# The add of the row sums of heads 0 to 15 put on GpSimd, and the list of steps laid anew

**Profiler page.** How to read it: one execution, slowest core, us unless ns; L and a number is a source line. 1 busy time by engine, 2 the same in 40 slices (tenths; PEclk the granted TensorE clock), 3 DMA queues, 4 the chain that set the end, 5 groups by cost and what they waited for, 6 DMA issues and landing times.

```text
span 287.4 us, 7259 instructions; the slowest of 8 cores (285.2 to 287.4 us)
## 1 busy us (share of the span) xinstructions
PE 277.8 (97%) x2850; PEld 243.1 (85%) x2850; DVE 185.4 (65%) x572; ACT 135.6 (47%) x306; POOL 54.2 (19%) x105
## 2 busy tenths in 40 slices
PE   7999999999999999999999999999999999899997
PEld 4799997669999889889999889889888988787875
DVE  3648688651459798644397879553689885027733
ACT  2456416744322666833323776643131385345650
POOL 1804910000283000000490000002470001040000
DMA  6995846697464204834472415115481002651001
GB/s 156 293 314 127 197 55 182 168 254 164 109 153 126 64 4 105 198 83 99 107 179 48 150 35 119 43 44 117 102 204 42 4 24 41 145 130 36 2 5 40
DMA packets 21764, 32.10 MB, mean 112 GB/s; under 512 B 5564, under 2 KB 17306, under 8 KB 21723
## 3 DMA queue, kind: packets, MB, share of 16 engines
q1 hardware_dynamic: 17154, 22.66, 30.7%
q0 software_dynamic: 3552, 7.83, 12.3%
q10 hardware_dynamic: 1024, 1.15, 1.4%
HBM read 11.93 MB, written 0.57 MB: 44 GB/s over the span
## 4 chain that ended last, share of the span: by engine, by line
PE 71%; DMA 15%; ACT 6%; DVE 5%; issue 2%; SPq 1%; POOL 0%; ACTq 0%; DVEq 0%
PE ring_banks L1001 38%; PE outputs_pair L1154 9%; PE ring_banks L1131 8%; PE ring_banks L1115 8%; PE ring_banks L1011 4%; DMA prob<-in_w_v_ip_dram 4%; DMA w_whole<-in_w_v_ip_dram 3%; DMA prob<-in_w_k_text_dram 3%; ACT prob L603 2%; DMA q_st<-max_rows 2%; DMA out_dram<-x_mid 2%; PE outputs_pair L1115 2%; PE ring_banks L1262 2%; DVE row_max L792 2%; DMA k_st<-k_lo 1%
## 5 line engine op out<-in xcount | busy, mean ns | idle before, releaser
L1001 PE MATMUL ring_banks<-w_hi,ctx_hi 128*125 128x320 f32 (+1 forms) x128 | 41.7, 325 | 0.5 <-ACT val L523 0.2
L1131 PE MATMUL ring_banks<-q_st,k_st 103*125 103x224 f32 x240 | 39.9, 285 | 0.5 <-DMA q_st<-max_rows 0.2
L809 DVE TENSOR_TENSOR prob<-ring_banks,semT 125x448 f32<-125x448 f32 x60 | 34.4, 619 | 8.8 <-PE ring_banks L1131 8.0
L1001 PE MATMUL ring_banks<-w_hi,ctx_lo 128*125 128x320 f32 (+1 forms) x128 | 39.6, 309 | 0.0
L1001 PE MATMUL ring_banks<-w_lo,ctx_hi 128*125 128x320 f32 (+1 forms) x128 | 39.6, 309 | 0.0
L1154 PE MATMUL outputs_pair<-prob,val 125*17 125x112 f32 x1280 | 37.4, 260 | 1.0 <-ACT prob L603 0.6
L603 ACT ACTIVATE prob<-prob 125x448 f32<-125x448 f32 x60 | 32.8, 577 | 11.8 <-DVE prob L809 11.4
L1115 PE MATMUL ring_banks<-k_st,q_st 96*112 96x376 f32 (+1 forms) x130 | 36.8, 354 | 1.5 <-ACT max_rows L523 0.4
L1131 PEld LDWEIGHTS ring_banks<-q_st,k_st 103*125 103x125 f32 x240 | 33.3, 188 | 4.8 <-issue 2.9
L797 DVE CUSTOM_DVE_ANT_0 ring_banks<-ring_banks,sem_f 112x298 f32<-112x298 f32 x80 | 37.3, 466 | 0.0
L1154 PEld LDWEIGHTS outputs_pair<-prob,val 125*17 125x17 f32 x1280 | 28.6, 97 | 7.4 <-ACT prob L603 3.0
(11 more groups left out here) (141 smaller groups left out, 485.4 us busy)
## 6 DMA issues: line engine op xcount, KB each, us to landing
ctx_in<-in_ctxT_dram SPq DMA_DIRECT2D x4, 752.0 KB, 6.3
k_st<-k_hi POOLq DMA_DIRECT2D x16, 141.0 KB, 2.8
k_st<-k_hi SPq DMA_DIRECT2D x16, 141.0 KB, 3.0
q_st<-q_hi SPq DMA_DIRECT2D x24, 84.0 KB, 2.2
k_st<-k_hi POOLq DMA_DIRECT2D x16, 94.0 KB, 2.4
k_st<-k_hi SPq DMA_DIRECT2D x16, 94.0 KB, 2.2
q_st<-q_hi SPq DMA_DIRECT2D x24, 56.0 KB, 2.3
wq<-in_Wq_dram SPq DMA_DIRECT2D x2, 576.0 KB, 12.2
```

Of the source, the lines that this page charges most:

```text
L809: nc.vector.tensor_tensor(prob[0:CT, n % 2, c * GROUP_W:(c + 1) * GROUP_W].rearrange("p (h s) -> p h s", h=4), bank(b, "exp", 0, g, c)[0:C ...
L1001: last = nc.tensor.matmul(dst, *terms[t], start=(t == 0), stop=(t == n - 1))
L1131: last = nc.tensor.matmul(t[0:CT, r * PAIR_W:r * PAIR_W + PAIR_W], k_st[place][0:K_EXP, p, c * CT:c * CT + CT], q_st[place][0:K_EXP, p, :] ...
```

**Starting point.**

| | before |
|---|---|
| median of 3 runs | 290.72 us (289.93 to 291.55) |
| profiled execution, its own time | 289.22 us |
| span of its slowest core | 287.4 us (all cores 285.2 to 287.4) |
| TensorE matmul busy | 277.8 us (97%) |
| VectorE busy | 185.4 us (65%) |
| ScalarE busy | 135.6 us (47%) |
| GpSimd busy | 54.2 us (19%) |
| granted TensorE clock | 1.0 on all cores |

**Task.**

```python
# layer 0; layer 1 is alike, with a mask on the image part and without the spatial mask
text_out = softmax(q_h @ k_h.T * scale) @ v_h                   # [S, C] after the heads are merged
ip_out = softmax(scores + SEM_SCALE * sem) * spatial_mask @ ip_v_h
hs = text_out + IP_SCALE * ip_out
out = hs @ Wout + bout
out = out + residual
```

**Change tried.** VectorE keeps the add of heads 16 to 19 (64 columns). The add of heads 0 to 15 (256 columns) is made by GpSimd, as soon as `oT` 1 has been scaled. `hsT` waits for both. The first two waits of the new function keep GpSimd's semaphore counts in step; the last one makes it wait for its own add.

```diff
@@ VectorE, after the third piece
                     dve.wait_ge(*freed(b, *step))
-                    for part, dst in zip(hs2, (hs[:, 0:MOST * DH], hs[:, MOST * DH:C])):
-                        last = nc.vector.tensor_tensor(dst, dst, part, ALU.add)
-                    last.then_inc(hs_done, 1)
+                    few = hs[:, MOST * DH:C]
+                    nc.vector.tensor_tensor(few, few, hs2[1], ALU.add).then_inc(hs_done, 1)
@@ GpSimd
+            def sum_of_most(b, lay):
+
+                pool.wait_ge(keys_seen, steps_so_far(b, ("oT", lay, 2), ("k", 0, KC - 1)))
+                if steps_so_far(b, ("oT", lay, 2), ("kip",)) > 0:
+                    pool.wait_ge(ip_k_done, steps_so_far(b, ("oT", lay, 2), ("kip",)))
+                pool.wait_ge(*freed(b, "oT", lay, 1))
+                most = hs[:, 0:MOST * DH]
+                nc.gpsimd.tensor_tensor(most, most, hs2[0], ALU.add).then_inc(hs_most_done, 1)
+                pool.wait_ge(hs_most_done, turn_of[b, lay] + 1)
+
             def step_of_pool(b, step):
+                if step[0] == "oT" and step[2] == 2:
+                    sum_of_most(b, step[1])
@@ TensorE
                 elif kind == "hsT":
                     pe.wait_ge(hs_done, turn_of[b, step[1]] + 1)
+                    pe.wait_ge(hs_most_done, turn_of[b, step[1]] + 1)
                     rows_transposed(b, step, hs)
```

The whole list of steps is another one; the same steps stand in it, at other places. Two stretches around a sum, before and after:

```diff
-1.mT.0.1 0.oT.1.0 1.exp.0.1.0 1.exp.0.1.1 1.ks.0.1 1.v.1.0 1.exp.0.1.2 0.oT.1.1 0.oT.1.2 1.exp.0.2.0 1.ks.1.1 1.exp.0.2.1 2.next 1.exp.0.2.2 1.pv.0.0
+0.oT.1.0 1.exp.0.0.2 1.exp.0.1.0 1.exp.0.1.1 1.v.1.0 1.exp.0.1.2 0.oT.1.1 1.kip 0.oT.1.2 1.exp.0.2.0 1.exp.0.2.1 1.ks.1.1 1.exp.0.2.2 1.pv.0.0
...
-3.exp.1.4.1 3.exp.1.4.2 2.hsT.1 3.pv.1.3 3.pv.1.4 3.oT.1.0 3.oT.1.1 3.oT.1.2 2.out.1 3.hsT.1 2.store.1 3.store.1 3.out.1 2.fill.7.324
+3.exp.1.3.1 3.exp.1.3.2 3.pv.1.2 3.exp.1.4.0 3.exp.1.4.1 3.exp.1.4.2 2.hsT.1 3.pv.1.3 3.pv.1.4 3.oT.1.0 3.oT.1.1 3.oT.1.2 2.out.1 3.hsT.1 3.out.1
+2.store.1 3.store.1 2.fill.7.324
```

More of the change, by code:

```diff
@@ L53 @@
 ORDER = """
[L54 to L65, removed]
@@ L66 @@
-1.max.0.16 0.pv.1.2 1.mT.0.0 1.max.0.17 0.exp.1.3.1 0.exp.1.3.2 1.max.0.18 1.semT.0 1.ks.1.2 1.ks.1.3 1.max.0.19 1.max.0.12 0.exp.1.4.0 0.qs.1.1
-0.exp.1.4.1 1.max.0.13 1.extra 0.exp.1.4.2 1.ks.0.3 1.max.0.14 1.ks.0.0 0.pv.1.3 1.max.0.15 1.ks.0.2 1.exp.0.0.0 1.exp.0.0.1 1.exp.0.0.2 0.pv.1.4
-1.mT.0.1 0.oT.1.0 1.exp.0.1.0 1.exp.0.1.1 1.ks.0.1 1.v.1.0 1.exp.0.1.2 0.oT.1.1 0.oT.1.2 1.exp.0.2.0 1.ks.1.1 1.exp.0.2.1 2.next 1.exp.0.2.2 1.pv.0.0
-1.pv.0.1 1.begin.v.1.1 1.exp.0.3.0 1.v.1.1 0.hsT.1 1.masked 1.exp.0.3.1 1.exp.0.3.2 1.exp.0.4.0 1.pv.0.2 1.exp.0.4.1 1.exp.0.4.2 0.store.1 0.out.1
@@ L70 @@
[L70 to L89, removed]
@@ L90 @@
-2.exp.1.4.2 3.max.1.18 2.pv.1.3 3.max.1.12 3.max.1.14 2.pv.1.4 3.exp.1.0.0 3.exp.1.0.1 2.oT.1.0 3.exp.1.0.2 3.mT.1.1 2.oT.1.1 3.exp.1.1.0 3.exp.1.1.1
-3.exp.1.1.2 2.oT.1.2 3.pv.1.0 3.qs.1.3 3.exp.1.2.0 3.exp.1.2.1 3.exp.1.2.2 3.pv.1.1 3.exp.1.3.0 3.exp.1.3.1 3.exp.1.3.2 3.pv.1.2 3.exp.1.4.0
-3.exp.1.4.1 3.exp.1.4.2 2.hsT.1 3.pv.1.3 3.pv.1.4 3.oT.1.0 3.oT.1.1 3.oT.1.2 2.out.1 3.hsT.1 2.store.1 3.store.1 3.out.1 2.fill.7.324
+0.qs.0.0 0.ctx.0.0 0.warm.0 0.weight.0 0.ctx.0.1 0.ctx.0.2 0.ks.0.0 0.weight.1 0.kt.0 0.ks.0.1 0.gram.0 0.weight.2 0.k.0.0 0.k.0.1 0.qs.0.1 0.weight.3
@@ new lines @@
+0.q.0 0.k.0.2 0.weight.4 0.v.0.0 0.tp.0 0.v.0.1 0.qs.0.2 0.weight.5 0.tpT.0 0.begin.v.0.2 0.tpn.0 0.v.0.2 0.masks.0 0.qs.0.3 0.mask.1 0.max.0.0
+0.sem.0 0.max.0.1 0.begin.v.0.3 0.max.0.8 0.v.0.3 0.max.0.9 0.semT.0 0.ks.0.2 0.max.0.2 0.max.0.3 0.begin.k.1.0 0.max.0.10 0.begin.k.1.1 0.max.0.11
+0.max.0.4 0.max.0.5 0.k.1.0 0.max.0.6 0.max.0.7 0.max.0.16 0.k.1.1 0.begin.v.1.1 0.mT.0.0 0.load.0 0.max.0.17 0.ks.0.3 0.max.0.18 0.begin.v.1.0 1.next
+0.max.0.19 0.aux.1 0.max.0.12 0.v.1.0 0.max.0.13 0.v.1.1 0.residual.0 0.ones.0 0.exp.0.0.0 0.max.0.14 0.exp.0.0.1 0.exp.0.0.2 0.max.0.15 0.v.1.2
@@ new lines @@
+0.exp.0.1.0 0.exp.0.1.1 0.pv.0.0 0.mT.0.1 0.exp.0.1.2 0.exp.0.2.0 0.ipk.1 0.aux.0 0.load.1 0.exp.0.2.1 0.exp.0.2.2 0.pv.0.1 0.wo.0 0.exp.0.3.0
+0.exp.0.3.1 0.exp.0.3.2 0.pv.0.2 0.exp.0.4.0 0.exp.0.4.1 0.exp.0.4.2 0.ipkT.1 0.kip 0.pv.0.3 1.ctx.0.0 0.pv.0.4 0.oT.0.0 0.oT.0.1 0.ks.1.0 0.oT.0.2
+0.ipv.1 0.masked 0.hsT.0 0.wq.1 1.kt.0 0.extra 1.ctx.0.1 0.out.0 1.ctx.0.2 0.ks.1.3 0.ks.1.2 1.q.0 0.xT.1 1.v.0.0 0.q.1 0.ks.1.1 0.qs.1.1 1.k.0.0
+1.k.0.1 1.k.0.2 1.gram.0 1.tp.0 0.max.1.0 1.tpn.0 1.qs.0.1 0.max.1.8 1.v.0.1 0.max.1.2 1.begin.v.0.2 0.max.1.10 1.ks.0.0 1.qs.0.0 1.tpT.0 0.qs.1.0
@@ new lines @@
+0.max.1.4 1.v.0.2 0.qs.1.2 0.max.1.6 1.begin.v.0.3 0.max.1.16 1.sem.0 0.max.1.18 1.begin.k.1.0 0.mT.1.0 0.max.1.12 1.v.0.3 0.qs.1.3 0.max.1.14 1.k.1.0
+1.qs.0.3 1.begin.k.1.1 0.mT.1.1 1.max.0.0 1.max.0.1 0.exp.1.0.0 1.k.1.1 0.exp.1.0.1 1.max.0.8 1.max.0.9 1.max.0.2 0.exp.1.0.2 0.exp.1.1.0 0.exp.1.1.1
+0.exp.1.1.2 1.max.0.3 0.pv.1.0 1.max.0.10 1.qs.0.2 1.ks.0.3 1.ks.0.1 0.exp.1.2.0 1.max.0.11 0.exp.1.2.1 0.exp.1.2.2 1.max.0.4 1.max.0.5 0.pv.1.1
+1.max.0.6 0.exp.1.3.0 1.max.0.7 1.max.0.16 0.pv.1.2 2.next 1.mT.0.0 1.max.0.17 0.exp.1.3.1 0.exp.1.3.2 1.max.0.18 1.semT.0 1.max.0.19 0.exp.1.4.0
@@ new lines @@
+1.max.0.12 0.exp.1.4.1 1.max.0.13 0.exp.1.4.2 1.extra 1.max.0.14 0.pv.1.3 1.max.0.15 1.exp.0.0.0 1.exp.0.0.1 0.pv.1.4 1.ks.1.3 1.ks.0.2 1.mT.0.1
+0.oT.1.0 1.exp.0.0.2 1.exp.0.1.0 1.exp.0.1.1 1.v.1.0 1.exp.0.1.2 0.oT.1.1 1.kip 0.oT.1.2 1.exp.0.2.0 1.exp.0.2.1 1.ks.1.1 1.exp.0.2.2 1.pv.0.0
+1.pv.0.1 1.begin.v.1.1 1.exp.0.3.0 1.v.1.1 1.exp.0.3.1 0.hsT.1 1.exp.0.3.2 1.exp.0.4.0 1.pv.0.2 1.exp.0.4.1 1.exp.0.4.2 0.out.1 1.pv.0.3 1.pv.0.4
+1.masked 1.oT.0.0 1.oT.0.1 1.oT.0.2 0.store.1 1.residual.0 2.q.0 1.hsT.0 1.v.1.2 1.ks.1.0 1.qs.1.1 2.qs.0.0 1.ks.1.2 2.qs.0.3 2.ctx.0.0 2.ctx.0.1
@@ new lines @@
+1.out.0 2.ctx.0.2 1.qs.1.0 2.kt.0 1.xT.1 2.ks.0.3 2.k.0.0 1.qs.1.3 1.q.1 2.k.0.1 2.k.0.2 2.v.0.0 2.tp.0 1.max.1.0 1.max.1.8 2.gram.0 2.tpn.0 1.qs.1.2
+1.max.1.2 1.max.1.10 2.tpT.0 2.begin.v.0.1 1.max.1.4 2.ks.0.1 2.sem.0 1.max.1.6 2.v.0.1 1.max.1.16 2.begin.v.0.2 1.max.1.18 2.qs.0.1 1.mT.1.0
+1.max.1.12 2.v.0.2 1.max.1.14 2.begin.k.1.0 2.begin.k.1.1 1.mT.1.1 2.max.0.0 2.ks.0.0 2.max.0.1 2.k.1.0 2.max.0.8 2.k.1.1 2.semT.0 2.max.0.9
+1.exp.1.0.0 2.max.0.2 2.max.0.3 2.begin.v.0.3 2.max.0.10 1.exp.1.0.1 2.v.0.3 2.max.0.11 2.qs.0.2 1.exp.1.0.2 2.max.0.4 1.exp.1.1.0 2.max.0.5
@@ new lines @@
+1.exp.1.1.1 2.max.0.6 1.exp.1.1.2 1.pv.1.0 2.max.0.7 1.exp.1.2.0 2.max.0.16 1.exp.1.2.1 1.exp.1.2.2 2.max.0.17 1.pv.1.1 2.mT.0.0 1.exp.1.3.0 2.ks.0.2
+1.exp.1.3.1 2.max.0.18 1.exp.1.3.2 2.max.0.19 2.max.0.12 1.pv.1.2 1.exp.1.4.0 2.extra 2.max.0.13 2.max.0.14 1.exp.1.4.1 1.exp.1.4.2 2.max.0.15
+1.pv.1.3 1.pv.1.4 2.ks.1.2 2.masked 2.mT.0.1 2.kip 1.oT.1.0 2.exp.0.0.0 2.exp.0.0.1 2.exp.0.0.2 2.v.1.0 2.exp.0.1.0 2.exp.0.1.1 2.exp.0.1.2 1.oT.1.1
+1.oT.1.2 2.exp.0.2.0 2.begin.v.1.1 2.exp.0.2.1 2.pv.0.0 2.pv.0.1 2.exp.0.2.2 2.exp.0.3.0 2.v.1.1 1.hsT.1 2.exp.0.3.1 2.exp.0.3.2 2.ks.1.1 2.exp.0.4.0
@@ new lines @@
+2.pv.0.2 2.exp.0.4.1 3.next 2.exp.0.4.2 1.out.1 2.pv.0.3 2.pv.0.4 1.store.1 2.oT.0.0 2.oT.0.1 2.v.1.2 2.ks.1.0 2.oT.0.2 3.ctx.0.0 2.residual.0
+2.qs.1.1 3.q.0 2.hsT.0 3.ctx.0.1 3.kt.0 2.out.0 3.ctx.0.2 2.xT.1 2.fill.2.304 2.q.1 3.k.0.0 3.k.0.1 3.k.0.2 2.max.1.0 2.qs.1.3 2.max.1.8 3.gram.0
+3.qs.0.3 2.max.1.2 2.max.1.10 3.tp.0 2.max.1.4 2.max.1.6 3.tpn.0 2.ks.1.3 3.v.0.0 3.qs.0.2 3.qs.0.1 2.max.1.16 2.qs.1.0 2.max.1.18 3.qs.0.0
+3.begin.v.0.1 2.qs.1.2 3.tpT.0 2.max.1.12 2.max.1.14 2.mT.1.0 3.ks.0.3 3.sem.0 3.v.0.1 2.mT.1.1 3.max.0.0 3.max.0.1 3.semT.0 3.max.0.8 3.ks.0.1
@@ new lines @@
+3.max.0.9 3.begin.k.1.0 3.max.0.2 3.max.0.3 3.max.0.10 3.k.1.0 3.max.0.11 3.max.0.4 3.begin.v.0.2 3.max.0.5 3.ks.0.0 3.begin.k.1.1 3.max.0.6 3.max.0.7
+3.k.1.1 3.mT.0.0 3.max.0.16 3.max.0.17 3.begin.v.0.3 3.max.0.18 3.v.0.2 3.max.0.19 3.max.0.12 3.v.0.3 3.exp.0.0.0 3.max.0.13 3.ks.0.2 3.residual.0
+3.exp.0.0.1 3.max.0.14 3.max.0.15 3.exp.0.0.2 2.fill.10.90 3.mT.0.1 3.exp.0.1.0 3.exp.0.1.1 3.exp.0.1.2 3.pv.0.0 3.exp.0.2.0 3.ks.1.1 3.exp.0.2.1
+3.exp.0.2.2 3.pv.0.1 3.exp.0.3.0 3.exp.0.3.1 3.exp.0.3.2 3.pv.0.2 3.exp.0.4.0 3.extra 3.exp.0.4.1 3.exp.0.4.2 3.pv.0.3 3.kip 2.fill.1.305 3.pv.0.4
@@ new lines @@
+3.oT.0.0 3.oT.0.1 2.exp.1.0.0 3.oT.0.2 3.ks.1.0 2.fill.1.303 3.ks.1.2 2.exp.1.0.1 3.begin.v.1.0 3.masked 3.hsT.0 2.exp.1.0.2 3.out.0 2.exp.1.1.0
+2.exp.1.1.1 3.qs.1.0 3.xT.1 3.q.1 3.qs.1.3 2.fill.1.313 3.v.1.0 2.pv.1.0 3.begin.v.1.1 2.exp.1.1.2 2.exp.1.2.0 3.v.1.1 3.v.1.2 3.qs.1.2 3.max.1.0
+3.max.1.8 2.pv.1.1 3.max.1.2 2.exp.1.2.1 2.exp.1.2.2 3.max.1.10 2.exp.1.3.0 3.max.1.4 2.exp.1.3.1 3.ks.1.3 2.exp.1.3.2 3.max.1.6 2.pv.1.2 3.mT.1.0
+2.exp.1.4.0 3.max.1.16 2.exp.1.4.1 3.max.1.18 3.qs.1.1 2.exp.1.4.2 2.pv.1.3 3.max.1.12 3.max.1.14 3.exp.1.0.0 3.exp.1.0.1 2.pv.1.4 2.oT.1.0
@@ L93 @@
+3.exp.1.0.2 3.mT.1.1 2.oT.1.1 3.exp.1.1.0 3.exp.1.1.1 3.exp.1.1.2 2.oT.1.2 3.pv.1.0 3.exp.1.2.0 3.exp.1.2.1 3.exp.1.2.2 3.pv.1.1 3.exp.1.3.0
```

(5 more changed lines are left out.)

**Effect.** Slower: a run takes 1.0% more time than it did.

The changed kernel takes 293.06 us (median of 8 runs, 292.0 to 295.1) against 290.73 us (median of 8 runs, 289.93 to 291.55) before: a ratio of 1.0100, 95% interval 1.0072 to 1.0128. It is slower by 1.0%.

A forecast was written before the change was run, and what follows sets the result against it. The prediction took TensorE to bound the kernel. It took 0.35 us in the tail and perhaps 0.3 us of shorter TensorE waits off the old time, 290.72 - 0.65, about 290.1 us, with a range from 288.0 to 292.8 us.

The forecast's parts named there:

- TensorE bounds the kernel and its work is not changed: Whole kernel: matmuls cover 40.00 of 40.00 us from 140 to 180 us; the change removes none of that work.
- The last sum would be ready 0.35 us earlier, and nothing stands between it and the end: Tail: with the large add on GpSimd, the last sum comes some 0.35 us earlier, all gained: minus 0.35 us.
- VectorE's freed 2.8 us would bring 0.3 us: Other seven sums: 8 x 0.35 = 2.8 us freed on VectorE, perhaps 0.3 us through shorter waits of TensorE.
- The new list may bring 2 us either way: Order of steps: stacking transfers and key pieces move many places; 2 us either way, TensorE being idle under 10 us.
- the strongest way to the other side: GpSimd's list: sums behind stackings or landings up to 1.6 us late, TensorE stands still, 293.0 us; slower by over 0.5%: 0.23.

**Why the prediction was wrong.**

**The measured outcome and its cause.** The kernel became slower by 1.0% (293.06 against 290.73 us), where I forecast 290.1 us with 292.8 us as the upper bound. The cause is one exchange in the new list. The query transfers of batch 1 go out in four quarters, and the new list puts quarter 2, with heads 4 and 5, last, where the old one had quarter 3, with heads 6 and 7. TensorE comes to heads 4 and 5 before the quarter has landed and pauses at about 100 us, for 0.92 us in the mean of the cores and up to 1.37 us in the profile; on all eight cores it goes on about 0.1 us after the landing. With that exchange undone and all else kept, GpSimd's add too, the kernel took 1.0030 (1.0009 to 1.0050) of the time before, against 1.0100 (1.0072 to 1.0128) with it; the 0.7% between them are about 2.0 us, give or take 1 us. With the new list and no add on GpSimd it took 1.0117 (1.0054 to 1.0180).

**Why a mean pause of 0.9 us costs about 2 us.** The kernel's time is that of its slowest core, and two things make that core lose more than the mean. The pause differs from core to core, and in some executions the pause on a core is long enough that TensorE's clock falls to 1.2 GHz behind it. Where that was seen side by side, in one execution of the new list without the add, a core with a pause of 2.30 us lost 1.44 us by the longer pause and a further 2.53 us while its clock was at 0.50, against a core with 0.83 us. In the 8 executions of the changed kernel, 11 of 64 core records have a mean clock below 1.0, with a mean span of 290.8 us against 288.4 us of the others, and in 6 of the 8 such a core was the slowest. In the 29 executions of the kernel before that the comparisons of the experiments use, none of 232 core records is below 1.0. It is not free of such falls: one execution outside these 29 took 292.78 us, with two cores at 0.988 and 0.994 and spans of 291.0 and 288.8 us. Nor is the clock the whole price. With the load of batch 2's context put later, and the pause still there, the kernel took 1.0094, although only 4 of 72 core records were below 1.0 and such a core was the slowest in only 2 of 9 executions; the slowest core had a mean span of 290.1 us there, against 288.4 us with the exchange undone. How much of the 2.0 us is clock and how much the spread of the pause was not separated.

**Point by point.**

- *TensorE bounds the kernel and its work is not changed.* Right: 2850 matmuls as before, and where the loss was traced it is waiting and clock.
- *The last sum would be ready 0.35 us earlier, and nothing stands between it and the end.* Wrong, in the path above all. TensorE stands in between: it works through the output product of another batch first, and its first transposing matmul begins 0.27 us after the last matmul of that product (their usual distance) and 1.20 us behind the scaled part, before and after. The sum was ready 0.98 us behind the scaled part instead of 1.11 us, and the copy of the transposed sum came at 1.69 us instead of 1.70 us. The gain was nil, and by these rows an add of the forecast length would not have brought more. Three terms were too small besides: GpSimd's add began 0.17 us behind the scaled part and not 0.05 us; it was put at 0.64 us, from adds of 24 and 596 columns of which the wider reads one operand as a single column, and took 0.73 us; and VectorE's small add was taken at its old 0.22 us and took 0.44 us in the tail, beside GpSimd's.
- *VectorE's freed 2.8 us would bring 0.3 us.* Not seen. VectorE's busy time fell by 1.4 us, since the small adds grew (0.38 instead of 0.22 us in the median), and no place was found where TensorE waited less for it.
- *The new list may bring 2 us either way.* This is the step that failed. The sum has the list at nothing, and one exchange in it cost about 2.0 us. I treated the list as noise around zero, and sized it by TensorE's idle total of under 10 us, though a pause could also cost clock, which is in no idle total. And its effect could be read. In the trace before, the last quarter is issued until 98.71 us, its third transfer from 98.13 us, and this took 2.7 us to land, so it landed near 100.8 us. Heads 6 and 7 are at 101.31 us and have some 0.5 us to spare; heads 4 and 5 begin just after 99.35 us and would wait about 1.3 us. The exchange stands in the two lists for whoever compares them.
- *A sum behind a stacking or a landing makes TensorE stand still (the strongest way to the other side, 293.0 us).* The time was nearly right and the mechanism was not at work: in the changed kernel GpSimd waited for VectorE's scaled part ahead of all eight sums (92.2 us in all), so it was never behind a stacking or a landing. But it is real: with the add in the old list the kernel took 1.0529, since GpSimd held the image keys back behind a sum. The new list has the image keys ahead of that sum.

**What stays open.** With the exchange undone 0.3% is left (0.1% to 0.5%). It agrees in size with more idle time at 28 to 34 us (0.67 against 0.23 us) and at 200 to 209 us (1.31 against 0.59 us), but neither was isolated. With the start of the old list the first was gone (0.17 us), under a pause at 100 us that hid its worth; and with a second transfer moved beside the exchange the kernel took 1.0013 (0.9993 to 1.0034) with as much idle time at these two places (0.53 and 1.33 us). It is not shown either why the same transfer lands at such different times; on two cores of one execution of the new list without the add SyncE began its last part at 96.88 and 96.85 us, it landed 3.0 and 4.4 us later, and TensorE went on at 99.94 and 101.38 us. Batch 2's load beside it is not the reason, since without it the pause stayed at 0.85 us. The price of the add by itself, on a list that suits both, was not measured; the new list without it and with it lie at 1.0117 and 1.0100, with intervals that overlap.

**What to carry to other kernels.**

When a change comes with a new order of steps, compare the orders engine by engine, and for each transfer that moved take its issue, its time to land and its first user from the old trace; the order is often worth more than the change that it was laid for. On several cores a wait is not priced by its mean: the core with the longest wait, or the one whose TensorE clock falls behind it, sets the time of all. Work given to an engine that walks through a list in order holds back all that stands behind it there, so its old neighbours must be moved with it.

**What the runs showed of the hardware that was not expected.**

TensorE's granted clock fell to 0.50 at or soon behind single short pauses: 2.30 us (granted clock 0.50 in the next 4 us), 1.31 and 1.46 us with the load of batch 2's context put later, 1.33 and 1.52 us with the start of the old list. Pauses of 1.34 and 1.37 us in the profile of the changed kernel left it at 1.00. So in this range the length of the pause alone doesn't decide it.

VectorE's add of 112x64 took 0.217 us alone and 0.38 us in the median beside GpSimd's add. In the tail it ran from 283.74 to 284.18 us, GpSimd's from 283.37 to 284.09 us; near 63 us from 63.33 to 63.71 us, GpSimd's from 62.90 to 63.62 us. It ended 0.09 us after GpSimd's both times. Where it began after GpSimd's had ended (190.49 us, GpSimd's until 189.67 us) it took 0.22 us again, and in the tail VectorE's scaling of 64 columns, which takes one input from TensorE's result banks, took 0.21 us beside GpSimd's add, as before the change. The Trainium skill (SBUF — State Buffer, "Who interferes with whom") says that a VectorE operation with both inputs in SBUF contends with GpSimd's reads, and that the later one waits for the earlier; the trace agrees. Work moved from VectorE to GpSimd is therefore not free for VectorE: 2.8 us were moved here, and VectorE's busy time fell by only 1.4 us.
